# Sorting with 16-bit one-hot matrices laid out tiles innermost, and changes around the expert stream

### Which function is being tuned?

```python
x = x + xattn(layernorm(x), token_ids, ctx, ctx, ctx)   # expert = token_ids // 3125
#   y = (silu(h @ ctx[e].T) * (h @ ctx[e].T)) @ ctx[e].T
h = layernorm(x)
scores = sigmoid(h @ router_weight.T)
groups = top2(sum of the two best (scores + bias) in each of 4 groups)
topk = top2(scores + bias in those groups); w = scores[topk] / sum
routed = sum_k w_k * relu2(h @ w_up[e_k]) @ w_down[e_k]
x = x + routed + relu2(h @ shared_up) @ shared_down
```

### What was edited?

- `lane`, `hit`, the spots and the one-hot matrices are 16-bit, and the tile index is the innermost axis of the matrices; `lane` and `tile_no` are stored whole (1024 and 256 numbers a partition). `at_lane` of the second sort is built by two instructions, not four. TensorE loads its weights from `at_lane` with a stride of 4 or 8 elements.
- The second sort gives the token (`source`) directly; a second set of 8 products gives the choice, and `dest` is worked out from both.
- TensorE runs 17 warm-up products, not 12, and 5 more behind the first `hidden`; ahead of the gathered tiles it runs 6 more (`bridge`).
- TensorE reads 4 of the pair registers before the stream and 27 inside it; VectorE reads all 31 ahead of it, and works out the steps for GpSimd there. GpSimd reads 2 steps, not 15: tiles 0 to 6 wait for tile 6, tiles 7 to 11 for tile 11, and 12 to 15 for a fixed number of pairs.
- The weights' six operations are spread over six pairs, and the second tile of the shared expert's second half moves from the stream to its end.

```diff
 NW1, NW2 = 6, 6
-SD_EARLY, EARLY_PAIRS = 2, 6
+SD_EARLY = 1
+ADD_BEHIND = {0: 5, 1: 6, 3: 7}
+ROW_GROUPS = {0: 6, 7: 11}
 ZERO_PARTS = 4
-WARM_UP = 12
+WARM_UP, KEEP_WARM, BRIDGE = 17, 5, 6
...
         ones = sb("ones", [P, P], BF16)
-        lane = sb("lane", [P, P])
+        lane = sb("lane", [P, P, NT], I16)
+        tile_no = sb("tile_no", [P, NR, K2 * NT], I16)
...
         pair_slot = sb("pair_slot", [P, NP2])
-        parts1 = sb("parts1", [P, NT, 2])
-        slot_no = sb("slot_no", [P, K2, NT])
+        token_no = sb("token_no", [P, NT], F16)
+        slot_no = sb("slot_no", [P, K2, NT], F16)
...
         within = sb("within", [P, E1, NT])
-        at_lane1 = sb("at_lane1", [P, NT, P], BF16)
-        at_tile1 = sb("at_tile1", [P, NT, NT])
-        what1 = sb("what1", [P, NT, NT, 2], BF16)
+        at_lane1 = sb("at_lane1", [P, NT // CT, P, CT], F16)
+        at_tile1 = sb("at_tile1", [P, NT, NT], F16)
+        what1 = sb("what1", [P, NT, NT], F16)
...
         cand = sb("cand", [P, K2, NT, E2])
-        at_lane2 = sb("at_lane2", [P, K2 * NT, P], F16)
-        at_tile2 = sb("at_tile2", [P, K2 * NT, NR])
-        what2 = sb("what2", [P, K2 * NT, NR], F16)
+        at_lane2 = sb("at_lane2", [P, K2, P, NT], F16)
+        at_tile2 = sb("at_tile2", [P, NR, K2 * NT], F16)
+        what2 = sb("what2", [P, NR, K2 * NT], F16)
...
             count(expert_no[:], [[1, E2]])
-            count(parts1[:, :, 0], [[0, NT]], channel=NT)
-            count(parts1[:, :, 1], [[1, NT]])
-            count(lane[:], [[1, P]])
+            count(tile_no[:], [[P, NR], [0, K2 * NT]])
+            count(token_no[:], [[1, NT]], channel=NT)
+            count(lane[:], [[1, P], [0, NT]])
...
             count(pair_slot[:], [[P, NP2]], channel=1)
-            count(slot_no[:], [[1, K2], [2 * P, NT]], channel=2)
+            count(slot_no[:], [[0, K2], [P, NT]], channel=1)
...
                     bounds_check=TOKENS - 1, oob_is_err=False).then_inc(xs_in[r], 16)
+            pool.wait_ge(dest_ready, 1)
             pool.wait_ge(steps_ready, 1)
-            steps = [pool.value_load(steps_reg[0:1, r:r + 1], min_val=Y_SLOTS + r + 1, max_val=Y_SLOTS + r + E2)
-                     for r in range(NR - 1)]
+            steps = {first: pool.value_load(steps_reg[0:1, r:r + 1], min_val=Y_SLOTS + r + 1, max_val=Y_SLOTS + r + E2)
+                     for first, r in ROW_GROUPS.items()}
+            waited = 0
             for r in range(NR):
-                if r < NR - 1:
+                if r in steps:
+                    waited += 1
                     pool.wait_ge(y_free, steps[r])
-                    pool.sem_inc(row_tile_done, 1)
-                    pool.wait_ge(row_tile_done, r + 1)
-                else:
-                    pool.wait_ge(y_free, Y_SLOTS + NP2)
+                    pool.sem_inc(row_group_done, 1)
+                    pool.wait_ge(row_group_done, waited)
+                elif r > max(ROW_GROUPS.values()):
+                    pool.wait_ge(y_free, Y_SLOTS + min(r + E2, NP2))
...
                     pe.wait_ge(lanes1_ready, 1 + j // CT)
-                    last = pe.matmul(INV1, at_lane1[:, j, :], what1[:, j, :, :].rearrange("p h c -> p (h c)"),
+                    last = pe.matmul(INV1, at_lane1[:, j // CT, :, j % CT], what1[:, :, j],
...
-            def warm_up():
-                for i in range(WARM_UP):
-                    pe.matmul(COUNT[:], ones[:], at_lane1[:, 0:CT, :].rearrange("p j n -> p (j n)"),
+            def warm_up(n):
+                for i in range(n):
+                    pe.matmul(COUNT[:], at_lane1[:, 0, :, 0], at_lane1[:, 0, :, :].rearrange("p n j -> p (n j)"),
+                              start=True, stop=True)
+
+            def bridge(n):
+                for i in range(n):
+                    pe.matmul(TB[1][:], at_lane1[:, 0, :, 0], at_lane1[:, 0, :, :].rearrange("p n j -> p (n j)"),
...
                 for j in range(K2 * NT):
-                    pe.wait_ge(lanes2_ready, 1 + j // CT)
-                    last = pe.matmul(INV2, at_lane2[:, j, :], what2[:, j, :],
+                    pe.wait_ge(lanes2_ready, 1 + j // NT)
+                    last = pe.matmul(INV2, at_lane2[:, j // NT, :, j % NT], what2[:, :, j],
                                      start=(j == 0), stop=(j == K2 * NT - 1))
                 last.then_inc(inverted2, 1)
+                for j in range(NT, K2 * NT):
+                    last = pe.matmul(SECOND, at_lane2[:, 1, :, j - NT], at_tile2[:, :, j],
+                                     start=(j == NT), stop=(j == K2 * NT - 1))
+                last.then_inc(second_found, 1)
...
             transpose_router()
-            warm_up()
+            warm_up(WARM_UP)
             pe.wait_ge(pairs1_ready, 1)
...
             hidden(0, e[0])
+            warm_up(KEEP_WARM)
...
             shared_up_block(7)
-            shared_down_tile(0)
             pe.wait_ge(wd_in, 16)
             pe.wait_ge(pairs2_ready, 1)
-            e = pair_experts(mybir.EngineType.PE, e_reg2, 0, NP2, NR - 1, E2 - 1)
+            e = pair_experts(mybir.EngineType.PE, e_reg2, 0, 4, NR - 1, E2 - 1)
+            shared_down_tile(0)
+            pe.wait_ge(dest_ready, 1)
+            bridge(BRIDGE)
             transpose_slots(0)
...
                 if n == 0:
-                    shared_down_tile(1)
+                    e += pair_experts(mybir.EngineType.PE, e_reg2, 4, NP2, NR - 1, E2 - 1)
...
                 link(V.tensor_tensor(within[:], within[:], own1[:], ALU.mult))
                     link(V.tensor_reduce(spot1[:], within[:].rearrange("p e j -> p j e"), AXX, ALU.add))
-                then(V.tensor_scalar(hi1[:], spot1[:], 7, None, ALU.arith_shift_right))
+                then(V.tensor_scalar(hi1[:], spot1[:], TOKENS - P, None, ALU.bitwise_and))
                 link(V.tensor_scalar(lo1[:], spot1[:], P - 1, None, ALU.bitwise_and))
                 dve.wait_ge(consts, CONSTS_PLACE)
-                link(V.tensor_tensor(at_tile1[:], expert_no[:, 0:NT].unsqueeze(1).broadcast_to([P, NT, NT]),
-                                     hi1[:].unsqueeze(2).broadcast_to([P, NT, NT]), ALU.is_equal))
-                V.tensor_tensor(what1[:], at_tile1[:].unsqueeze(3).broadcast_to([P, NT, NT, 2]),
-                                parts1[:].unsqueeze(2).broadcast_to([P, NT, NT, 2]), ALU.mult).then_inc(what1_ready, 1)
+                link(V.tensor_tensor(at_tile1[:], tile_no[:, 0:NT, 0:NT],
+                                     hi1[:].unsqueeze(1).broadcast_to([P, NT, NT]), ALU.is_equal))
+                V.tensor_tensor(what1[:], at_tile1[:], token_no[:].unsqueeze(1).broadcast_to([P, NT, NT]), ALU.mult
+                                ).then_inc(what1_ready, 1)
                 for j in range(0, NT, CT):
-                    V.tensor_tensor(at_lane1[:, j:j + CT, :], lane[:].unsqueeze(1).broadcast_to([P, CT, P]),
-                                    lo1[:, j:j + CT].unsqueeze(2).broadcast_to([P, CT, P]), ALU.is_equal
+                    V.tensor_tensor(at_lane1[:, j // CT], lane[:, :, 0:CT],
+                                    lo1[:, j:j + CT].unsqueeze(1).broadcast_to([P, P, CT]), ALU.is_equal
                                     ).then_inc(lanes1_ready, 1)
...
                 with nc.allow_low_precision(reason="whole numbers below 1024"):
-                    V.tensor_reduce(token_of[:], INV1.rearrange("p (h c) -> p h c", c=2), AXX, ALU.add
-                                    ).then_inc(tokens_ready, 1)
+                    V.tensor_copy(token_of[:], INV1).then_inc(tokens_ready, 1)
...
                 s4 = biased[:].rearrange("p t (g e) -> p (t g) e", g=GROUPS)
-                then(V.tensor_tensor(pairs[:, :, 0:3], s4[:, :, 0:3], s4[:, :, 1:4], ALU.add))
-                then(V.tensor_tensor(pairs[:, :, 3:5], s4[:, :, 0:2], s4[:, :, 2:4], ALU.add))
-                link(V.tensor_tensor(pairs[:, :, 5:6], s4[:, :, 0:1], s4[:, :, 3:4], ALU.add))
+                then(V.tensor_tensor(pairs[:, :, 0:4].rearrange("p n (a b) -> p n a b", a=2),
+                                     s4[:, :, 0:2].unsqueeze(3).broadcast_to([P, NT * GROUPS, 2, 2]),
+                                     s4[:, :, 2:4].unsqueeze(2).broadcast_to([P, NT * GROUPS, 2, 2]), ALU.add))
+                halves = s4.rearrange("p n (a b) -> p n a b", a=2)
+                link(V.tensor_tensor(pairs[:, :, 4:6], halves[:, :, :, 0], halves[:, :, :, 1], ALU.add))
...
                 settle()
-                for k in range(K2):
-                    then(V.tensor_tensor(hit[:, k], expert_no[:].unsqueeze(1).broadcast_to([P, NT, E2]),
-                                         top_i[:, :, k:k + 1].broadcast_to([P, NT, E2]), ALU.is_equal))
-                settle()
+                link(V.tensor_tensor(hit[:], expert_no[:].unsqueeze(1).unsqueeze(1).broadcast_to([P, K2, NT, E2]),
+                                     top_i[:, :, 0:K2].rearrange("p t k -> p k t").unsqueeze(3)
```

(123 more changed lines are left out.)

### Where does the old version spend its time?

The page is one execution under the profiler, slowest core; times in us unless marked ns, Lnnn a source line. Parts: engine busy times, 40 slices in busy tenths (PEclk is TensorE's granted clock), DMA queues, the critical chain, the costliest instruction groups (busy, mean ns, idle before and its releaser), DMA issues.

```text
span 131.1 us, 2520 instructions
## 1 busy us (share of the span) xinstructions
PE 102.6 (78%) x591; PEld 79.9 (61%) x591; DVE 84.9 (65%) x299; ACT 47.9 (37%) x117; POOL 61.2 (47%) x85
## 2 busy tenths in 40 slices
PE   0496569899999999898959999998497999983000
PEld 0482459688899784354538887986385878861000
DVE  2856876977767688988901875774865772399500
ACT  4079252665533337735632545543021220000000
POOL 7257830000992400000777777357878632038750
PEclk9999855999999999999999999999999999999555
DMA  2816989132399995000186666646555321597230
GB/s 46 283 25 188 324 278 354 69 129 80 129 270 316 375 396 205 0 0 5 43 267 209 206 202 179 219 168 215 192 189 208 124 80 40 178 325 265 80 120 0
DMA packets 13902, 22.88 MB, mean 174 GB/s; under 512 B 2096, under 2 KB 8640, under 8 KB 13888
## 3 DMA queue, kind: packets, MB, share of 16 engines
q1 hardware_dynamic: 10528, 12.22, 27.4%
q0 software_dynamic: 3360, 10.49, 24.7%
HBM read 11.56 MB, written 4.19 MB: 120 GB/s over the span
## 4 chain that ended last, share of the span: by engine, by line
PE 40%; DVE 22%; issue 11%; DMA 10%; POOL 6%; DVEq 4%; ACT 2%; POOLq 1%; SPq 0%
PE Y L556 9%; PE H L548 7%; PE Y L465 5%; PE T L417 5%; PE H L454 4%; PE H L481 3%; DMA ctx_raw<-in_ctx 3%; DMA X<-in_x,token_of 3%; DVEq L229 3%; DVE Y L975 3%; PE M L511 3%; PE M L475 2%; POOL out L372 2%; DMA XS<-routed 2%; DMA routed<-Y,dest 2%
## 5 line engine op out<-in xcount | busy, mean ns | idle before, releaser
L353 POOL DMA_INDIRECT XS<-table,source x16 | 16.1, 1008 | 20.8 <-DVE source L961 16.2
L556 PE MATMUL Y<-WD,AT 128*128 (+1 forms) x62 | 19.8, 402 | 4.1 <-DVE AT L968 4.0
L367 POOL DMA_INDIRECT routed<-Y,dest x16 | 16.0, 1001 | 11.2 <-DVE Y L975 6.9
L548 PE MATMUL H<-XST,W 128*128 (+1 forms) x124 | 19.2, 277 | 0.3 <-issue 0.3
L548 PEld LDWEIGHTS H<-XST,W 128*128 128x128 f32 x124 | 16.7, 191 | 2.6 <-issue 1.4
L975 DVE SCALAR_TENSOR_TENSOR Y<-Y,mask 128x256 f32 (+1 forms) x31 | 15.0, 484 | 5.0 <-PE Y L556 2.4
L968 DVE TENSOR_TENSOR AT<-R 128x128 f32<-128x128 f32 x31 | 9.0, 290 | 11.6 <-ACT R L683 10.0
L341 POOL TENSOR_SCALAR XN<-X,mv 128x256 f32<-128x256 f32 x7 | 6.6, 947 | 18.7 <-DVE mv L860 18.6
L511 PE MATMUL M<-sd,GS 128*128 128x256 f32 x64 | 14.5, 380 | 0.5 <-DVE X L886 0.5
L481 PE MATMUL H<-XT,su 128*128 128x512 f32 x32 | 14.6, 600 | 0.0
L683 ACT ACTIVATE R<-H 128x128 f32<-128x128 f32 x31 | 8.6, 278 | 16.3 <-PE H L548 14.7
(11 more groups left out here) (156 smaller groups left out, 149.6 us busy)
## 6 DMA issues: line engine op xcount, KB each, us to landing
W<-WU SPq DMA_DIRECT2D x31, 128.0 KB
W<-WT SPq DMA_DIRECT2D x11, 256.0 KB, 4.0
WU<-in_L_ffn_w_up POOLq DMA_DIRECT2D x1, 2048.0 KB, 12.4
WD<-in_L_ffn_w_down POOLq DMA_DIRECT2D x1, 2048.0 KB, 15.1
XS<-routed SPq DMA_DIRECT2D x8, 256.0 KB, 4.1
ctx_raw<-in_ctx SPq DMA_DIRECT2D x2, 512.0 KB, 4.2
table<-XN SPq DMA_DIRECT2D x8, 128.0 KB, 7.5
su<-in_L_ffn_shared_up SPq DMA_DIRECT2D x1, 512.0 KB, 5.6
```

Source lines behind the costliest of these rows:

```text
L353: pool.indirect_dma_start(XS[:, r, :], None, table, bass.IndirectOffsetOnAxis(ap=source[:, r:r + 1], axis=0), bounds_check=TOKENS - 1, oob ...
L367: pool.indirect_dma_start(routed, bass.IndirectOffsetOnAxis(ap=dest[:, r:r + 1], axis=0), Y[:, r * D:(r + 1) * D], None, bounds_check=ROWS ...
L548: last = pe.matmul(H[use % 2][:, 0:P], W2[:, n % NW2, kb * F2:(kb + 1) * F2], XST[:, bass.ds(n * D - e * D + kb * P, P)], start=(kb == 0), ...
L556: pe.matmul(YB[use % 2][:, 0:D], AT[:, n % 2, :], WD[:, bass.ds(e * D, D)], start=True, stop=True).then_inc(y_ready, 1)
```

### How long did it take before?

| what | us |
|---|---|
| median of three runs | 132.38 |
| the profiled execution: its own time | 132.85 |
| its span | 131.1 |
| busy: TensorE / VectorE / ScalarE / GpSimd | 102.6 / 84.9 / 47.9 / 61.2 |
| GpSimd makes `lane` (128x128 f32), the longest of its number tables | 0.25, from 2.48 |
| GpSimd's last constant ends; TensorE begins to transpose the first layer's weights | 4.2; 5.13 |
| first sort: `at_lane` on VectorE; its products on TensorE | 4.79 to 6.08; 6.01 to 6.41 |
| gathers of `X`: issued from, to | 7.61, 17.9 |
| second sort: `source` ready; gathers of `XS` issued from, to | 61.56; 62.41, 83.1 |
| last masked add of the 31 pairs ends | 108.6 |
| last tile of `Y` sent; read back begins to be added; last output tile sent | 109.39; 114.67; 125.72 |

### What was predicted before the run?

It took the stream of 31 pairs and what starts it to carry the time, ahead of the last scatter and tail. Terms -1.1 + 0.4 - 0.9 - 0.4 - 3.1 = -5.1 us gave 127.3 us, range 124.9 to 130.2.

### What happened to the run time?

The kernel now needs 1.4% less time.

The kernel takes 131.8 us after the change (median of 20 runs, 129.8 to 133.4), against 132.7 us before (20 runs). The ratio is 0.986, with a 95% interval of 0.982 to 0.990, so about 1.9 us less. The medians differ by only 0.9 us: the ratio leaves out executions over 1.5% above the quickest of their kernel, which are 4 of the 20 before and 11 of the 20 after. 127.3 us was forecast, 5.1 us less.

A forecast was written before the change was run, and what follows sets the result against it.

The forecast's parts named there:

- 1.1 of clock: Front: a longer warm-up mostly removes TensorE's low clock from 16.4 to 23 us; half its 2.2 us excess, 1.1 us, gained.
- 0.9 and 0.4 of sort and choice: Second sort: at_lane halves from 2.49 us but only about 0.9 us comes out; pairs and hit give 0.4 us more.
- less 0.4: Front: the 1024-number lane table delays the constants that the weight transposes need, about 0.4 us lost.
- its slow path: Stream starts 2 us later through VectorE's 31 reads and the bridge, no clock gained: 133.1 us; chance of slower 0.03.
- The front loses 0.4 us to the larger number table and gains 1.1 us from a steady clock: Front, before the second sort: constants later by about 0.4 us, longer warm-up gains 1.1 us; first sort gains nothing.
- The second sort gives 0.9 us, its choice of experts 0.4 us: Second sort: at_lane halves, TensorE busy until 60.02 us leaves about 0.9 us; pairs and hit add 0.4 us.
- VectorE's three register reads leave the stream, 3.1 us: Stream: reads of 0.73, 1.35 and 1.07 us leave the chain, 3.1 us gained, using VectorE's idle time before the stream.
- GpSimd's scatters, one behind the other from the first on, set the end at about 104 us: Stream's end: from pair 14, fifteen scatters at 1.3 us make 19.5 us, ending about 104 us, eating some gain.
- The tail of 21.7 us is left alone: Behind the last scatter of Y at 109.39 us: the 21.7 us tail does not change.

### Why the forecast of 5.1 us came out as 1.9 us

The main cause is at the start of the 31 pairs. The change moves TensorE's register reads, 27 of 31, into the first pair, where the array stands idle for 2.33 us. Together with the 1.29 us of bridge products ahead of it, that idle time ate what the sort and the front had won, and behind it TensorE's granted clock can fall to about half (0.53 from 71.0 to 74.3 us in one execution that took 131.9 us, against 1.00 in one that took 129.8). With the start put back as before (no bridge, all registers read at once, a shared tile where the reads were), the same change takes 129.1 us instead of 131.8, 0.970 of the kernel before instead of 0.986. The 131.8 us come from another session; in the session of the 129.1 us, the change with only its number table altered, which costs it about 0.3 us, took 131.0 us (0.983). So the start is worth 1.5 to 2.7 us. Bridge, reads and shared tile were changed together, and their shares stay open.

The step of the forecast that failed is its sum for the start of the stream. The forecast let every microsecond won ahead of the stream (1.1 of clock, 0.9 and 0.4 of sort and choice, less 0.4) reach the pairs, and had no term for TensorE's own 27 reads, for the bridge or for the clock behind them; it named the bridge only in its slow path, there beside VectorE's reads. What the runs show in its place is 1.4 us given back in a quick execution (1.9 us if counted to the fourth tile), and more where the clock falls.

The steps one by one, by the profile of a quick execution (span 131.1 us before, 128.0 us after):

- *The front loses 0.4 us to the larger number table and gains 1.1 us from a steady clock.* Right in mechanism, both too small. The table takes 1.40 us where 0.25 us were needed, and the gathers of `X` start 0.88 us later, not 0.4. The clock stays full from 16.4 to 23 us, and the second layer's transposes start at 35.21 us, 1.02 us earlier than before. With the old warm-up products they start at 36.93 us, so the clock gave 1.7 us and the rest of the change lost 0.7 us there; that kernel's ratio is 0.996.
- *The second sort gives 0.9 us, its choice of experts 0.4 us.* Mis-sized, and carried on wrongly. `at_lane` halves as forecast (2.49 to 1.29 us), and TensorE's shared blocks do hide part of that, as the forecast said. The rows' gathers start 1.64 us earlier, of which 1.02 us are the front's, so the sort and the choice gave 0.6 us. But TensorE's products for the second pair end their wait only 0.26 us earlier in the chain of waits (70.84 to 70.58 us), and the fourth tile's transposes come 0.21 us later than before (71.77 to 71.98 us): the bridge (1.29 us), a second set of products (0.48 us) and the idle reads lie on TensorE, which was the one to be waited for there already. With the sorts' part alone the ratio is 1.005 (0.998 to 1.012): what this change is named after gains nothing by itself, since the 0.7 us lost in front cancel its 0.6 us.
- *VectorE's three register reads leave the stream, 3.1 us.* Right in mechanism and too small. From the second pair to the last masked add it is 4.4 us less. With VectorE's reads, GpSimd's steps and the weights put back where they were, the kernel takes 5.4 us more (135.2 against 129.8 us, both quick executions), and the last masked add comes 5.4 us later. The forecast counted three reads; a fourth (0.53 us), two operations for the steps (0.66 us) and four for the weights (0.91 us) lay in the chain before as well. The 31 reads and the steps do not quite fit into VectorE's idle time. Its first square comes at 69.54 us, at 69.55 before, though its input was ready 0.85 us sooner (ScalarE's relu begins at 68.29 us, at 69.14 before, and takes 0.28 us in both). That costs nothing here, since TensorE comes for it only behind its own reads.
- *GpSimd's scatters, one behind the other from the first on, set the end at about 104 us.* The first came at 83.79 us and the last at 105.93 us, 22.1 us behind it and not 19.5, since GpSimd stood still twice, for 1.58 and 1.59 us. The last add ended 2 us ahead of the last scatter, at 103.9 us, since tile 12 waits for pair 28 and the last four scatters follow at 1.28 us each. And the last scatter did not set the end: the chain of waits goes from the last pair through the shared tiles.
- *The tail of 21.7 us is left alone.* Wrong: it is 22.1 us. Seven shared tiles, 1.73 us each, now stand behind the last pair where there were six, and the third output waits 0.79 us for them. That is why no gain showed when tiles 12 to 14 were let go earlier (129.9 us in one execution at the same clock): the shared tiles hold the third output whether the scatters are quicker or not.

In sum the quick execution is 3.1 us shorter: 1.0 (front), 0.6 (sort and choice) and 4.4 (stream), less 1.4 given back at the start of the stream, 1.2 from the last add to the last scatter, and 0.4 in the tail. Each figure is rounded, and they are differences of two profiles, not measured one by one. The median execution after takes 2.0 us more than this quick one, while the execution profiled before (132.85 us) is close to its kernel's median of 132.7. So of the 3.1 us the medians keep 0.9 and the ratio 1.9.

The clock falls in the stream in three of the five profiles with the idle time (behind 2.49, 2.53 and 2.71 us of it, not behind 2.33 and 2.36 us), and in none of the three that stand idle there for 1.2 us at most in one piece (the kernel before, the sorts' part alone, the start put back). In how many of the other executions it falls is judged only from their mean clocks, and these mix in the clock behind the pairs: the profile with the start put back has a mean of 0.957 without any fall in the stream. Whether the bridge alone helps or harms was not tried.

The Trainium skill, "TensorE: Matmul & The Clock Gate", section "What's actually happening", says that a gate sets the array's clock by how busy the array has been recently, with two levels, 1.2 and 2.4 GHz. The traces agree: the stretch at a granted 0.53 follows 2.5 us without a product and has half as many products as the same stretch at 1.00. The same section calls the moment of a change run-variable; here, executions of one program stand at mean clocks from 0.935 to 0.971.

The Trainium skill, "VectorE: DVE Perf Modes", section "Mode 2×_1P — pack two bf16 into one 32-bit read", gives two results a cycle for 16-bit operands with a step of one. The trace agrees: one `at_lane` operation takes 0.684 us for 512 numbers before and 0.685 us for 1024 after.

### What carries over to other kernels?

Ask of every engine, not only of the one that a change frees, where its register reads and waits have gone, and whether TensorE stands idle for them: fill such a place with products that are needed anyway, since filler products give no work back. Halving an operation is worth only what its reader can take, and the constants that the new layout needs have a price at the start. Where a kernel's executions differ by their clock, compare profiles at the same clock and medians of many runs, since a single quick profile flatters the change. Keep one run of the whole change in every session, so that a part put back has its neighbour.

### What was not expected of the hardware?

- Idle TensorE time of 2.3 to 2.7 us did not always bring the clock down: it stayed at 1.00 in the profiles of the whole change (idle 2.33 us) and of the change with VectorE's reads back in the stream (2.36 us), fell to 0.53 and 0.55 over 3.3 us in two others (2.49 and 2.53 us), and to 0.52 over 6 us with the old warm-up products (2.71 us). Whether the slightly longer idle time is a cause of the fall or a part of it is not shown.
- GpSimd writes 512 16-bit numbers with gaps (four of every eight) in 1.61 us, and 1024 in a row in 1.40 us.
- A select on GpSimd (`AFFINE_SELECT`) over 16 numbers took 0.22 us before and 0.48 us after, where it ran beside VectorE's 16-bit `at_lane` operations. It was not tried apart from them:

```profile
4.94 0.75 DVE L793 TENSOR_TENSOR at_lane<-lane,lo 128x512 f16<-128x512 int16 x2
4.96 0.48 POOL L329 TENSOR_SCALAR_AFFINE_SELECT tie_bound<-tie_bound 128x16 f32<-128x16 f32 x1
```
